# Last step of a tower layer: output units and roots at earlier places, four closing units normalised one by one

### Which function is being tuned?

```python
h = take(W, x)                                   # x (2, 1024) tokens, rows of 256
y = layernorm(h)
q, k, v = split(y @ Wqkv.T + b)                  # 16 heads of 16
mask = triu(full((S, S), -10000.0), 1)
c = q
for _ in range(3):                               # the context is the next query
    c = softmax(c @ (k / 4).T + mask) @ v
h = h + c @ out_w.T + out_b                      # "out"
y = layernorm(h)                                 # "norm"
h = h + einsum(y, w1, w2) summed over 8 experts  # no nonlinearity between w1 and w2: "ffn"
```

### What was edited?

The four output units of batch 0, their roots, normalisations and transposes take earlier places of the last step's list; units out 4 and out 5 keep theirs. For batch 1 the variance, the root and the normalisation are made per unit (two blocks) and no longer per two units (four blocks). At the end, norm 6 changes places with ffn 5, and the normalisation of each of the last two output units stands directly behind that unit on VectorE. The amount of work is the same, but for two more small variance additions, roots and reciprocals.

```diff
@@ -183,11 +183,11 @@
 
 TAIL = [("out", 0), ("out", 1), ("out", 2), ("out", 3), ("norm", 0), ("norm", 1), ("norm", 2), ("norm", 3),
         ("out", 4), ("out", 5)]
-TAIL_AT = dict(zip((1, 4, 7, 10, 23, 25, 27, 29, 32, 35), range(len(TAIL))))
-ROOTS_AT, NORMS_AT = 17, (19, 21)
+TAIL_AT = dict(zip((0, 2, 4, 6, 18, 20, 22, 24, 32, 35), range(len(TAIL))))
+ROOTS_AT, NORMS_AT = 12, (14, 16)
 TAIL_FIRST = len(TAIL)
 TAIL += [("ffn", 0), ("ffn", 1), ("ffn", 2), ("norm", 4), ("norm", 5), ("ffn", 3), ("out", 6), ("out", 7),
-         ("ffn", 4), ("ffn", 5), ("norm", 6), ("norm", 7), ("ffn", 6), ("ffn", 7)]
+         ("ffn", 4), ("norm", 6), ("ffn", 5), ("norm", 7), ("ffn", 6), ("ffn", 7)]
 TAIL_BANK = [3 + u % 4 if u < TAIL_FIRST else (3, 4, 5, 6, 0, 1, 2)[(u - TAIL_FIRST) % 7] for u in range(len(TAIL))]
 TAIL_BY_ACT = [kind == "norm" for u, (kind, _) in enumerate(TAIL)]
 
@@ -669,11 +669,10 @@
                 if kind == "v" and a % 2 == 0:
                     make_mid(x_n - 1)
 
-            def tail_roots(n, count):
-
-                act.wait_ge(e_var, n + count)
-                act.activation(std[:, 4 * n:4 * (n + count)], var[:, 4 * n:4 * (n + count)],
-                               ACT.Sqrt).then_inc(e_std, count)
+            def tail_roots(first, blocks, known):
+
+                act.wait_ge(e_var, known)
+                act.activation(std[:, first:first + blocks], var[:, first:first + blocks], ACT.Sqrt).then_inc(e_std, 1)
 
             def copy_max(s, T):
 
@@ -714,7 +713,7 @@
                         copy_max(s, 1)
                     if what == "nat" and not has_next:
                         if at[0] == ROOTS_AT:
-                            tail_roots(0, 2)
+                            tail_roots(0, 8, 2)
                         if at[0] in TAIL_AT:
                             tail_copy(TAIL_AT[at[0]])
 
@@ -730,8 +729,9 @@
 
             for u in range(TAIL_FIRST, len(TAIL)):
                 kind, a = TAIL[u]
-                if (kind, a) in (("norm", 4), ("norm", 6)):
-                    tail_roots(a // 2, 1)
+                if kind == "norm" and a % 2 == 0:
+                    tail_roots(2 * a, 2, a - 1)
+                    tail_roots(2 * a + 2, 2, a)
                 tail_copy(u)
 
 
@@ -754,10 +754,10 @@
                 link(last)
                 dve.tensor_scalar_add(var[:, 4 * n:4 * n + 4], mv[:, 4 * n:4 * n + 4, 1], EPS).then_inc(ready, 1)
 
-            def normalise(n, root, dst):
-                dve.wait_ge(root, n + 1)
-                link(dve.reciprocal(rstd[:, 4 * n:4 * n + 4], std[:, 4 * n:4 * n + 4]))
-                for k in range(4 * n, 4 * n + 4):
+            def normalise(first, count, root, known, dst):
+                dve.wait_ge(root, known)
+                link(dve.reciprocal(rstd[:, first:first + count], std[:, first:first + count]))
+                for k in range(first, first + count):
                     last = dve.tensor_scalar(dst[:, k % dst.shape[1], :], h[:, k, :], mv[:, k, 0:1], rstd[:, k:k + 1],
                                              ALU.subtract, ALU.mult)
                 return last
@@ -834,7 +834,7 @@
                     norm_stats(n, var_ready)
                     if n >= 1:
                         dve.wait_ge(job_done, jobs.index(("turn", 2 * n - 1, 0)) + 1)
-                    normalise(n, std_ready, hn).then_inc(hn_ready, 1)
+                    normalise(4 * n, 4, std_ready, n + 1, hn).then_inc(hn_ready, 1)
                 if kind == "turn" and a == 0:
                     for part in range(4):
                         turn_w(1, part)
@@ -930,12 +930,17 @@
                     for k in range(2 * a, 2 * a + 2):
                         last = dve.bn_aggr(mv[:, k, :], stats[:, k, :])
                     link(last)
-                    if a % 2 == 1:
-                        n = a // 2
-                        dve.tensor_scalar_add(var[:, 4 * n:4 * n + 4], mv[:, 4 * n:4 * n + 4, 1], EPS).then_inc(e_var, 1)
+                    if a >= 4:
+                        dve.tensor_scalar_add(var[:, 2 * a:2 * a + 2], mv[:, 2 * a:2 * a + 2, 1], EPS).then_inc(e_var, 1)
+                    elif a % 2 == 1:
+                        dve.tensor_scalar_add(var[:, 2 * a - 2:2 * a + 2], mv[:, 2 * a - 2:2 * a + 2, 1], EPS).then_inc(e_var, 1)
 
             def tail_norm(n):
-                normalise(n, e_std, hn2).then_inc(e_hn, 1)
+
+                if n < 2:
+                    normalise(4 * n, 4, e_std, 1, hn2).then_inc(e_hn, 1)
+                else:
+                    normalise(2 * n + 4, 2, e_std, n, hn2).then_inc(e_hn, 1)
 
             def step(s, has_ctx, has_split, has_next):
                 for what, *at in PLAN:
@@ -970,10 +975,11 @@
             divide(last_step, 1, False)
             turn_half(last_step, 1)
             tail_norm(2)
+            tail_norm(3)
             for u in range(TAIL_FIRST, len(TAIL)):
                 tail_unit(u)
-                if TAIL[u] == ("ffn", 4):
-                    tail_norm(3)
+                if TAIL[u][0] == "out":
+                    tail_norm(TAIL[u][1] - 2)
 
 
         @block.tensor
@@ -1057,7 +1063,7 @@
                 elif u < TAIL_FIRST:
                     pe.wait_ge(nat_used, NN * STEPS)
                 if kind == "norm":
-                    pe.wait_ge(e_hn, a // 2 + 1)
+                    pe.wait_ge(e_hn, a // 2 + 1 if a < 4 else a - 1)
                     for kc in range(2):
                         for r in range(2):
                             last = pe.transpose(bank[:, 256 * kc + P * r:256 * kc + P * (r + 1)],
```

### Where does the old version spend its time?

The page is one execution under the profiler, slowest core; times in us unless marked ns, Lnnn a source line. Parts: engine busy times, 40 slices in busy tenths (PEclk is TensorE's granted clock), DMA queues, the critical chain, the costliest instruction groups (busy, mean ns, idle before and its releaser), DMA issues.

```text
span 854.8 us, 17005 instructions
## 1 busy us (share of the span) xinstructions
PE 812.3 (95%) x6018; PEld 415.7 (49%) x6018; DVE 731.6 (86%) x1393; ACT 552.0 (65%) x1122; POOL 257.6 (30%) x485
## 2 busy tenths in 40 slices
PE   2979968999999999999999999999999999999997
PEld 2767755344444444444444444444444444444456
DVE  3557737989999999999999999999999999899645
ACT  1224303577877787777867787777777777677661
POOL 7721000323334333433333333333232212312210
PEclk9989989899999999999999999999999999999999
DMA  9986989446754676447844666457744775450103
GB/s 240 264 252 203 259 193 189 78 61 101 119 78 83 98 101 96 83 80 100 120 74 82 95 107 94 80 85 100 103 82 72 99 110 72 80 84 6 26 8 104
DMA packets 53691, 93.21 MB, mean 109 GB/s; under 512 B 13652, under 2 KB 39528, under 8 KB 50280
## 3 DMA queue, kind: packets, MB, share of 16 engines
q1 hardware_dynamic: 47592, 73.26, 51.6%
q0 software_dynamic: 3552, 14.68, 6.1%
q10 hardware_dynamic: 2464, 4.19, 1.9%
HBM read 70.53 MB, written 18.87 MB: 105 GB/s over the span
## 4 chain that ended last, share of the span: by engine, by line
PE 81%; DMA 7%; DVE 5%; POOL 3%; ACT 2%; issue 2%; SPq 1%; POOLq 0%; DVEq 0%; ACTq 0%
PE ps L1039 24%; PE ps L1024 23%; PE ps L1008 22%; PE ps L1011 5%; DMA work<-in_L_ffn_w 3%; PE ps L1077 3%; POOL h L540 2%; DVE mx L811 2%; PE ps L996 2%; DMA vst<-v_ones 2%; PE ps L1125 1%; DMA v_ones<-vt 1%; PE ps L1048 1%; PE ps L1131 1%; DMA qst<-mrow 1%
## 5 line engine op out<-in xcount | busy, mean ns | idle before, releaser
L696 ACT ACTIVATE work<-ps 128x512 f32<-128x512 f32 (+1 forms) x960 | 478.2, 555 | 149.7 <-PE ps L1024 132.3
L811 DVE TENSOR_REDUCE mx<-ps 128x1 f32<-128x512 f32 (+3 forms) x912 | 535.5, 650 | 28.1 <-PE ps L1011 18.8
L1008 PE MATMUL ps<-kst,qst 96*128 96x512 bf16 (+3 forms) x1152 | 323.2, 330 | 10.3 <-DMA vst<-v_ones 6.6
L1024 PE MATMUL ps<-qst,kst 99*128 99x512 bf16 (+3 forms) x1152 | 306.4, 328 | 5.7 <-ACT work L696 3.1
L1039 PE MATMUL ps<-work,vst 128*32 128x512 f32 (+3 forms) x2304 | 221.3, 494 | 0.7 <-POOL work L597 0.7
L597 POOL TENSOR_SCALAR_AFFINE_SELECT work<-work 128x512 f32<-128x512 f32 x192 | 125.0, 651 | 240.1 <-ACT work L696 238.2
L1008 PEld LDWEIGHTS ps<-kst,qst 96*128 96x128 bf16 x1152 | 112.9, 98 | 107.1 <-DVE mx L811 49.2
L1024 PEld LDWEIGHTS ps<-qst,kst 99*128 99x128 bf16 x1152 | 100.5, 98 | 127.8 <-ACT work L696 52.1
L1011 PE MATMUL ps<-mask_r,mask_l 128*128 128x128 bf16 x768 | 148.3, 221 | 0.0
L1039 PEld LDWEIGHTS ps<-work,vst 128*32 128x32 f32 x2304 | 57.6, 109 | 104.1 <-ACT work L696 49.2
L1011 PEld LDWEIGHTS ps<-mask_r,mask_l 128*128 128x128 bf16 x768 | 75.9, 99 | 30.9 <-issue 0.5
(11 more groups left out here) (87 smaller groups left out, 424.6 us busy)
## 6 DMA issues: line engine op xcount, KB each, us to landing
qst<-q_parts SPq DMA_DIRECT2D x144, 128.0 KB, 6.4
kst<-k_parts SPq DMA_DIRECT2D x144, 128.0 KB, 7.1
vst<-v_ones SPq DMA_DIRECT2D x24, 512.0 KB, 10.6
work<-in_L_ffn_w POOLq DMA_DIRECT2D x24, 256.0 KB, 6.9
work<-in_L_ffn_w POOLq DMA_DIRECT2D x6, 1024.0 KB, 10.2
q_parts<-qT SPq DMA_DIRECT2D x64, 96.0 KB, 2.0
v_ones<-vt SPq DMA_DIRECT2D x16, 256.0 KB, 5.8
q_parts<-qst SPq DMA_DIRECT2D x16, 192.0 KB, 8.2
```

What stands on the lines that cost most here:

```text
L696: act.activation(dst, src, ACT.Exp).then_inc(key_used, 1)
L811: dve.tensor_reduce(mx[:, heads[0]:heads[-1] + 1, i, half], src, AX.X, ALU.max).then_inc(nat_used, 1)
L1008: last = pe.matmul(o, qst[0:KS, s.u, q0:q0 + P], kst[0:KS, s.u, S * a + k0:S * a + k0 + w], start=True, stop=not diag)
L1024: last = pe.matmul(ps[:, ST_BANK + unit % ST_RING, x_h * w:(x_h + 1) * w], kst[0:KM, s.u, S * a + P * j:S * a + P * (j + 1)], qst[0:KM, s. ...
```

### How long did it take before?

| | before |
|---|---|
| timed, median of 3 | 857.02 us |
| profiled execution, its own time | 856.81 us |
| span in the profile | 854.8 us |
| TensorE (PE) busy | 812.3 us, 95% |
| VectorE (DVE) busy | 731.6 us, 86% |
| ScalarE (ACT) busy | 552.0 us, 65% |
| chain that ended last: PE / DMA / DVE / ACT | 81% / 7% / 5% / 2% |

### What did the forecast say?

It took ScalarE's exponentials to pace the last step and the closing units' path to set the end. From 857.02 us, 0 for the moved places and 0.6 us gained at the close gave 856.4 us, range 854.7 to 858.2.

### Faster or slower?

About level: a run takes 0.24% more time than it did.

Over 20 executions of each, the changed kernel takes 858.53 us (median; 856.45 to 860.76) and the kernel before 856.40 us (854.15 to 857.68). The ratio is 1.0024, with a 95% interval of 1.0016 to 1.0033: slower, by 1.4 to 2.8 us. The forecast was 856.4 us, with a range up to 858.2. It was worked out from 857.02 us, the median of three executions of the kernel before, so as a difference it said 0.6 us less, where the medians give 2.1 us more.

What follows compares the result with a forecast made beforehand.

Steps and rivals of the forecast that it cites:

- The root, the return to the exponential and the four copies of transposes still have to pass ScalarE before output unit 4: Last step, ScalarE: claimed this work stays ahead of output unit 4 despite the earlier root; 0 us, give or take 1.
- has four output units ahead of the third row of the list before and after, so it should come to that row at the same time: Start of the last step, TensorE: claimed the third row is reached at an unchanged time, work being moved and none removed.
- I expect the pause to move and not to go away: 0 us, give or take 1: Last step: claimed TensorE's 2.49 us standstill at the root's table load only moves; 0 us, give or take 1.
- The rival that the prediction named: Last step: earlier table load lengthens pause and low clock by 3 us or more, time 860 us; chance of slower 0.11.
- VectorE as having slack: Last step before output unit 4: claimed VectorE has slack while ScalarE is busy 3.91 of 4.00 us; no separate size.
- 0.6 us gained: Closing units: normalising one by one ends the last transposes at 847.2 and starts the products then, not at 847.83.
- The prediction's remark on the later transfers: Kernel's end: output transfers of units 4 and 5 start later, but the last one stays behind them; no size given.

### Why was the prediction wrong?

The main cause of the slowdown is the earlier place of batch 0's transposes. From the first output unit of the last step to output unit 4 (`out 4`, which keeps its place) the kernel before takes 28.06 us and the changed one 29.48. With root and normalisations early but the transposes left at their old places it is 28.11 us (14.32 + 13.79), and the kernel's time does not change (ratio 1.0001, interval 0.9986 to 1.0016); with the transposes early as well, 28.96 us (14.31 + 14.65), and the ratio is 1.0013 (0.9999 to 1.0027). So the transposes account for some 0.85 of the 1.42 us. These two intervals overlap; it is the stretch in the trace that separates them.

1. *"The root, the return to the exponential and the four copies of transposes still have to pass ScalarE before output unit 4": this step failed.* It took the work ahead of output unit 4 to be the same in both kernels and priced the move at 0 us, give or take 1. In the kernel before, not all of that stood ahead of output unit 4. TensorE can run only three score chunks ahead of ScalarE's exponentials (the kernel has a ring of three buffers for them). With the transposes late, three of ScalarE's four copies of them, 0.6 us each, fall among the exponentials that TensorE still needs before output unit 4, and the last falls behind: it ends at 821.86, after output unit 4 has started at 821.62. With the transposes early all four copies stand ahead, the last ending 2.5 us before unit 4, and TensorE then waits 0.59 us for a score buffer with nothing left to fill in. ScalarE's busy time up to output unit 4 is 20.50 us before (10.31 + 10.19), 20.51 with root and normalisations alone early, 21.13 with the transposes early too, 21.15 in the changed kernel: 0.65 us of its work was pulled ahead of unit 4. All eight profiles agree: 20.39 to 20.51 us in the five with the transposes late, 21.13 to 21.25 in the three with them early. Behind unit 4, where ScalarE has slack in both kernels, the stretch to the first closing unit is 9.07 us in both.

2. *TensorE "has four output units ahead of the third row of the list before and after, so it should come to that row at the same time": nearly, but 0.4 us was missed.* With the four output units early and nothing else moved, the stretch up to the root takes 16.66 us instead of 16.27; ScalarE's work in it is the same and its idle time 0.38 us more. The time of that run, ratio 1.0010 (0.9995 to 1.0025), does not resolve so little.

3. *"I expect the pause to move and not to go away: 0 us, give or take 1": right for the table load.* TensorE's pause grew from 2.49 to 3.04 us, but the earlier root and normalisations alone change nothing: 37.18 us from the first output unit to the first closing unit against 37.13. The longer pause matters in one way: the value product behind it runs at a low clock, 1.94 us where others take 1.06, the early transposes stand behind it, and ScalarE waits 1.88 us for them where its longest wait there was 1.47. In the changed kernel the idle time of ScalarE from root to unit 4 is 1.99 us (14.78 - 12.79) against 1.60. With the 0.65 us of point 1 and the 0.38 of point 2 these 0.39 us make up the 1.42. The rival that the prediction named, a table load that lengthens pause and low clock by 3 us, was thus the wrong one, though it pointed at the right half of the change: the pause grew by 0.55 us, and the mean clock from root to unit 4 is 0.88 against 0.86. The prediction also read VectorE as having slack from a window in which it is busy for 3.73 of 4.00 us; over the whole stretch it is 4.33 of 11.79 us, so the slack is there.

4. *Closing units normalised one by one, "0.6 us gained": right, in part by luck.* From the addition of unit out 6 to the end of the last product, 11.09 us became 10.48. But the prediction had all of the gain in an earlier start of the last two products. Counted from that addition they start after 7.01 us (842.81 to 849.82) instead of 7.39 (840.44 to 847.83), so 0.38 us earlier; the other 0.24 us, uncounted, are that they take 3.47 us behind the transposes and took 3.71 before. And the sum stopped at the last product. Behind it, 3.27 us became 4.01, because an instruction fetch of about 8 KB now falls into the last output transfer, and the kernel ends with that transfer. With VectorE's code shifted by 40 instructions, in one execution, no fetch falls there, and the end takes 3.33 us with the same closing units and the same transfers close together. The prediction's remark on the later transfers was right that they do not hold back the last.

So the step lost 1.42 us and the closing part 0.13, where 0 lost and 0.6 gained were forecast. With the places alone changed the ratio is 1.0019 (1.0006 to 1.0033), with the closing units alone 1.0006 (0.9990 to 1.0022), together 1.0024. The 1.55 us of the two traces lie at the low end of the interval of 1.4 to 2.8; what remains up to the median is not explained by the traces. The step also varies by itself: from the first output unit to the first closing unit, five profiles with the transposes late took 37.07 to 37.90 us, three with them early 38.03 to 38.81.

### What carries over to other kernels?

When work is moved along a list that two engines share, count for each engine what stands ahead of the next fixed point, and not only whether it is done in the same step: here a copy that used to run beside a long product cost its full time once it stood ahead of the exponentials that this product's engine waits for. Fill-in work for an engine that waits did best, in this kernel, late in the waiting stretch, and not right behind the pause that lets it start. And a sum for the end of a kernel goes to the last transfer's landing, with everything that is transferred then, code included.

### What did the runs show of the hardware?

An instruction fetch can sit on the path at the end. In the kernel after, a fetch on the queue q14 of the instruction kind ran at 855.2 to 855.4 us, among the packets of the last transfer. In the two profiles with such a fetch SyncE's last wait, for the output transfers, is 2.5 us, and from the last product to the end it is 4.01 and 4.04 us; in the six without, 1.8 us, and 3.25 to 3.33. By what path the fetch holds back the transfer is not shown. From the view of waits of the kernel after (engine, line, awaited: us, times, longest):

```profile
SPq L235 <- DMA out<-h: 2.5, 1, 2.5
```

The Trainium skill, "Runtime: NRT & Kernel Launch", section "Instruction fetch mechanics", says that each engine fetches its code in blocks through a DMA queue of its own and that crossing a block is mostly hidden. In the middle of this kernel the traces agree so far that a fetch on q14 between 810.4 and 810.8 us before and one between 814.5 and 815.0 us after left no wait that they show; at the end it was not hidden, and cost 0.7 us.

TensorE's granted clock fell after the pause at the table loads. In windows of 1 us it is 1.00 before the dip and behind it and, but for the windows at its edges, 0.50 in the dip, the lower of its two levels of 1.2 and 2.4 GHz. At the low level the value product took 1.94 us instead of 1.06. When the dip came and how long it lasted varied from run to run: the windows at 0.50 are those from 814 to 817 us in the kernel before, and those from 810 to 816 us in the run with the closing units alone, which has the same step and the pause 2.9 us earlier. There the mean clock from root to output unit 4 was 0.73 where it had been 0.86, and the stretch took 12.57 us where it had been 11.79.
